# Routing with standing weights, values projected first, and head 0's scores beside the projection of queries and keys

### What is the reference?

```python
    def _L1_ffn_ref(x, W_qkv, b_qkv, W_gate, b_gate, A, B_lora, W_proj, b_proj):
        ...
        b, s, d = x.shape
        n_exp, rank = (A.shape[0], A.shape[1])
        scaling = ALPHA / rank
        head_dim = d // H
        scale = head_dim ** (-0.5)
        t = b * s
        x_flat = x.reshape(t, d)
        qkv_base = x @ W_qkv.T + b_qkv
        logits = x_flat @ W_gate.T + b_gate
        router_probs = jax.nn.softmax(logits, axis=-1)
        top_k_weights, top_k_indices = jax.lax.top_k(router_probs, TOP_K)
        a_down = jnp.einsum('td,nrd->tnr', x_flat, A)
        expert_out = jnp.einsum('tnr,nor->tno', a_down, B_lora) * scaling
        dispatch = jnp.zeros((t, n_exp), x.dtype).at[jnp.arange(t)[:, None], top_k_indices].add(top_k_weights)
        sparse_out = jnp.einsum('tno,tn->to', expert_out, dispatch)
        qkv = qkv_base + sparse_out.reshape(b, s, 3 * d)
        qkv = qkv.reshape(b, s, 3, H, head_dim).transpose(2, 0, 3, 1, 4)
        q, k, v = (qkv[0], qkv[1], qkv[2])
        attn = jax.nn.softmax(jnp.einsum('bhqd,bhkd->bhqk', q, k) * scale, axis=-1)
        out = jnp.einsum('bhqk,bhkd->bhqd', attn, v)
        out = out.transpose(0, 2, 1, 3).reshape(b, s, d)
        return out @ W_proj.T + b_proj
    ...
    x = x + _L1_ffn_ref(_layernorm(x, axis=-1)[None], ...)[0]
```

### Which lines change?

Routing now holds the gate and low-rank weights stationary and moves the tokens, in three pieces of 432, 424 and 424 columns: the gate first (8 output rows), then the low-rank rows (128 output rows). The logits are turned back to tokens for the choice of experts; the dispatch weights are turned to rows, spread over the 16 ranks by a product with a 0/1 matrix, and multiplied onto the low-rank rows, which are split straight into the seventh feature block. The phase that turned them goes. Values are projected before queries and keys. Queries and keys come in alternating blocks; in the same phase the values are scaled and split, head 0 is loaded back after the third block, and one score tile of head 0 follows each of the pieces 13 to 22, its maximum, shift and shift rows made there too. The attention starts with head 1's score tiles; heads 1 and 2 are loaded at its start.

```diff
+def route_phase(nc, f_hi, f_lo, w_gate_t, b_gate, a_t, ident):
...
-        W = NE1 + P
+        W, THIRDS = NE1 + P, [(0, 432), (432, 424), (856, 424)]
...
-                for t in range(NT):
+                def product(to, c, w0, w1):
                     for kb in range(KB):
                         for a, b in ((0, 0), (0, 1), (1, 0)):
-                            last = pe.matmul(tile(t, 0, W), f[a][:, kb, t * P:(t + 1) * P], w[b][:, kb, :],
-                                             start=t % 3 == 0 and kb == 0 and (a, b) == (0, 0), stop=True,
-                                             skip_group_check=True)
-                last.then_inc(multiplied, 1)
+                            last = pe.matmul(to[0:w1 - w0, c, 0:THIRDS[c][1]], w[a][:, kb, w0:w1], f[b][:, kb, cols(c)],
+                                             start=kb == 0 and (a, b) == (0, 0), stop=kb == KB - 1 and a == 1)
+                    return last
+                pe.wait_ge(split, 2)
+                for c in range(3):
+                    product(narrow, c, 0, NE1).then_inc(gated, 1)
+                product(wide, 0, NE1, W).then_inc(downed, 1)
+                pe.wait_ge(gate_s, 3)
+                for t in range(NT):
+                    last = pe.transpose(turned[:, t, :], gate[:, t * P:(t + 1) * P], ident[0:NE1, 0:NE1])
+                last.then_inc(turned_s, 1)
+                for c in (1, 2):
+                    product(wide, c, NE1, W).then_inc(downed, 1)
+                pe.wait_ge(dispatch_s, 1)
+                for t in range(NT):
+                    last = pe.transpose(narrow[0:NE1, t // 4, t % 4 * P:(t % 4 + 1) * P], dispatch[:, t, :], ident[:, :])
+                last.then_inc(rows_turned, 1)
+                pe.wait_ge(rows_s, 3)
+                pe.wait_ge(spread_s, 1)
+                for c in range(3):
+                    pe.matmul(narrow[:, c, 0:THIRDS[c][1]], spread[:, :, :].rearrange("p e r -> p (e r)"), dispatch_rows[:, cols(c)],
+                              start=True, stop=True).then_inc(broad_s, 1)
...
+                for c in range(3):
+                    act.wait_ge(gated, c + 1)
+                    act.activation(gate[:, cols(c)], narrow[0:NE1, c, 0:THIRDS[c][1]], ACT.Identity, bias=bias[:, 0:1])\
+                        .then_inc(gate_s, 1)
...
+                act.wait_ge(rows_turned, 1)
+                for c, n in enumerate((4, 4, 2)):
+                    act.activation(dispatch_rows[:, 4 * c * P:(4 * c + n) * P], narrow[0:NE1, c, 0:n * P], ACT.Copy)\
+                        .then_inc(rows_s, 1)
+                for c in range(3):
+                    act.wait_ge(down_s, c + 1)
+                    act.activation(f_hi[:, KB, cols(c)], down[:, cols(c)], ACT.Copy).then_inc(hi_s, 1)
...
-                s.done(v.scalar_tensor_tensor(out=dispatch[:, :, :], in0=second[:, :, :], scalar=LORA_SCALE,
-                                              in1=probs[:, :, :], op0=ALU.mult, op1=ALU.mult))
-                s.wait()
-                for t in range(NT):
-                    s.done(v.tensor_tensor(down[:, t, :].rearrange("p (n r) -> p n r", r=RANK),
-                                           tile(t, NE1, W).rearrange("p (n r) -> p n r", r=RANK),
-                                           dispatch[:, t, :].unsqueeze(2).to_broadcast([P, NE1, RANK]), ALU.mult))
-def queries_keys_phase(nc, f_hi, f_lo, w_t, b_lora, b_qkv, qk_dram):
+                v.scalar_tensor_tensor(out=dispatch[:, :, :], in0=second[:, :, :], scalar=LORA_SCALE,
+                                       in1=probs[:, :, :], op0=ALU.mult, op1=ALU.mult).then_inc(dispatch_s, 1)
+                for c in range(3):
+                    v.wait_ge(downed, c + 1)
+                    v.tensor_copy(down[:, cols(c)], wide[:, c, 0:THIRDS[c][1]]).then_inc(copied, 1)
+                for c in range(3):
+                    v.wait_ge(copied, c + 1)
+                    v.wait_ge(broad_s, c + 1)
+                    v.tensor_tensor(down[:, cols(c)], down[:, cols(c)], narrow[:, c, 0:THIRDS[c][1]], ALU.mult).then_inc(down_s, 1)
+                for c in range(3):
+                    v.wait_ge(hi_s, c + 1)
+                    v.tensor_tensor(f_lo[:, KB, cols(c)], down[:, cols(c)], f_hi[:, KB, cols(c)].bitcast(F32), ALU.subtract)
...
+                    rows = slice(j // 2 * P, (j // 2 + 1) * P)
+                    sp.dma_start(qk_dram[j % 2 * 2, rows, :], hi[:, j % 2, :].bitcast(F32)).then_inc(stored[j % 2], 16)
+                    sp.dma_start(qk_dram[j % 2 * 2 + 1, rows, :], lo[:, j % 2, :].bitcast(F32))\
                         .then_inc(stored[j % 2], 16)
+                    if j == 2:
+                        sp.wait_ge(stored[0], 32)
+                        sp.wait_ge(stored[1], 32)
+                        sp.wait_ge(blank_s, 2)
+                        for dest, source in head_loads(head0, qk_dram, 0):
+                            sp.dma_start(dest.bitcast(F32), source).then_inc(head_in, 16)
+                    if j == 9:
+                        sp.wait_ge(rows_s, 1)
+                        sp.wait_ge(ones_s, 1)
+                        for k in range(2):
+                            sp.dma_start(q_shift[HC + k:HC + k + 1, :].rearrange("a (t p) -> a t p", p=P).bitcast(F32),
+                                         shift_rows[k * NT:(k + 1) * NT, :].bitcast(F32)).then_inc(shift_in, 16)
+                sp.wait_ge(shift_in, 32)
                 for k in range(2):
                     sp.wait_ge(stored[k], QB // 2 * 32)
+            @block.gpsimd
+            def _(pool):
+                pool.memset(k_ones[HC:P, :].bitcast(F32), 0.0).then_inc(blank_s, 1)
+                pool.memset(q_shift[HC:P, :].bitcast(F32), 0.0).then_inc(blank_s, 1)
+                pool.wait_ge(blank_s, 2)
+                pool.memset(k_ones[HC:HC + 2, :].bitcast(F32), 1.0).then_inc(ones_s, 1)
...
+                def beside(i):
+                    t = i - SCORE0
+                    if i == 2:
+                        pe.wait_ge(v_spread, 1)
+                        pe.matmul(turned[:, :], spread[:, :], ident[:, :], start=True, stop=True).then_inc(v_turned, 1)
+                    if t == 0:
+                        pe.wait_ge(head_in, 8 * 16)
+                    if 0 <= t < NT:
+                        if t:
+                            pe.wait_ge(most_s, t)
+                        at = slice(t * P, (t + 1) * P)
+                        for c, (k0, wide) in enumerate(KEYS_AT):
+                            pe.matmul(banks[:, c, 0:wide], q_both[:, at], k_twice[:, k0:k0 + wide], start=True, stop=False)
+                            last = pe.matmul(banks[:, c, 0:wide], q_both[:, at], k_low[:, k0:k0 + wide], start=False, stop=True)
+                        last.then_inc(scored, 1)
+                    if t == NT + 1:
+                        pe.wait_ge(shift_s, 2)
+                        pe.transpose(turned[0:2 * NT, :], shift[:, :, :].rearrange("p k t -> p (k t)"), ident[:, :])\
+                            .then_inc(shift_turned, 1)
...
                         last.then_inc(multiplied, 1)
+                        beside(i)
...
+                        if V0 <= i < V0 + NT:
+                            act.wait_ge(v_s, 7)
+                            t = i - V0
+                            act.activation(values[:, t, :, 0:HC], v_rows[:, t, :].rearrange("p (h c) -> p h c", c=HC), ACT.Copy,
+                                           scale=v_scale[:, 0:1]).then_inc(v_hi_s, 1)
...
+                def beside(i):
+                    t = i - SCORE0 - 1
+                    if i == 1:
+                        v.tensor_reduce(v_top[:, :], v_most[:, :], AXX, ALU.max).then_inc(v_s, 1)
+                        v.wait_ge(v_s, 1)
+                        v.tensor_scalar(spread[:, :], ident[:, :], 0.0, v_top[:, 0:1], ALU.mult, ALU.add).then_inc(v_spread, 1)
+                    if i == 4:
+                        v.wait_ge(v_turned, 1)
+                        v.tensor_reduce(v_top[:, :], turned[:, :], AXX, ALU.max).then_inc(v_s, 1)
+                        v.wait_ge(v_s, 2)
+                        power_below(v, v_s, 2, v_top[:, :], v_power[:, :], v_scale[:, :])
+                        v.memset(values[:, :, :, HC:LOW], 1.0).then_inc(v_s, 1)
+                    if V0 < i <= V0 + NT:
+                        u = i - V0 - 1
+                        v.wait_ge(v_hi_s, u + 1)
+                        v.scalar_tensor_tensor(out=values[:, u, :, LOW:VW],
+                                               in0=v_rows[:, u, :].rearrange("p (h c) -> p h c", c=HC),
+                                               scalar=v_scale[:, 0:1], in1=values[:, u, :, 0:HC],
+                                               op0=ALU.mult, op1=ALU.subtract).then_inc(v_lo_s, 1)
+                    if 0 <= t < NT:
+                        v.wait_ge(scored, t + 1)
+                        v.tensor_reduce(least[:, t:t + 1], banks[:, :, :].rearrange("p b c -> p (b c)")[:, 0:N], AXX, ALU.max,
```

(178 more changed lines are left out.)

61 lines of the change are left out of this document (13 added, 48 removed).

### What did one profiled run look like?

How to read it: one execution, slowest core, us unless ns; L and a number is a source line. 1 busy time by engine, 2 the same in 40 slices (tenths; PEclk the granted TensorE clock), 3 DMA queues, 4 the chain that set the end, 5 groups by cost and what they waited for, 6 DMA issues and landing times. The chain is left out here.

```text
span 4602.5 us, 70007 instructions
## 1 busy us (share of the span) xinstructions
PE 4120.5 (90%) x26991; PEld 2730.3 (59%) x26991; DVE 2336.2 (51%) x4570; ACT 1140.7 (25%) x2194; POOL 180.8 (4%) x223
## 2 busy tenths in 40 slices
PE   3995999999997899999999798799798859879997
PEld 2663555555555455555555588347544458757777
DVE  8985433333335433333333445668843833367774
ACT  5651111101101111111111221104411412047772
POOL 0000000000000000000000000000000000022220
PEclk9997999999998999999999899899999959989999
DMA  3771211121211111111111110422142114143322
GB/s 91 160 158 49 80 51 33 50 54 55 55 54 66 47 54 52 54 53 53 51 53 23 56 42 3 156 51 85 42 132 76 46 51 136 65 92 71 71 48 92
DMA packets 309786, 312.17 MB, mean 68 GB/s; under 512 B 174819, under 2 KB 265643, under 8 KB 309342
## 3 DMA queue, kind: packets, MB, share of 16 engines
q1 hardware_dynamic: 290286, 246.74, 20.0%
q0 software_dynamic: 10528, 52.71, 3.2%
q10 hardware_dynamic: 8656, 8.25, 0.5%
HBM read 239.31 MB, written 68.20 MB: 67 GB/s over the span
## 5 line engine op out<-in xcount | busy, mean ns | idle before, releaser
L1031 PE MATMUL rgcn_sums<-rgcn_counts,x_part 128*128 128x512 f16 (+1 forms) x5760 | 1022.5, 340 | 5.7 <-issue 5.3
L1031 PEld LDWEIGHTS rgcn_sums<-rgcn_counts,x_part 128*128 128x128 f16 x5760 | 560.7, 98 | 459.2 <-issue 7.6
L1003 PE MATMUL rgcn_prod<-w_hi,rgcn_m_hi 128*128 128x384 f16 x2160 | 707.0, 327 | 27.3 <-DVE rows L1117 27.3
L1003 PE MATMUL rgcn_prod<-w_lo,rgcn_m_hi 128*128 128x384 f16 x2160 | 707.1, 327 | 0.0
L1003 PE MATMUL rgcn_prod<-w_hi,rgcn_m_lo 128*128 128x384 f16 x2160 | 706.8, 327 | 0.0
L1065 ACT ACTIVATE rgcn_m_hi<-rgcn_mean 128x512 f16<-128x512 f32 (+1 forms) x324 | 173.0, 551 | 1503.8 <-DVE rgcn_mean L1106 1399.6
L1117 DVE SCALAR_TENSOR_TENSOR rows<-rgcn_prod,rgcn_unscale,rows 128x384 f32<-128x384 f32 x360 | 221.9, 617 | 561.5 <-PE rgcn_prod L1003 561.5
L1106 DVE TENSOR_TENSOR rgcn_mean<-rgcn_sums,rgcn_inv 128x512 f32<-128x512 f32 (+1 forms) x288 | 161.0, 587 | 643.0 <-PE rgcn_sums L1031 633.0
L1003 PEld LDWEIGHTS rgcn_prod<-w_hi,rgcn_m_hi 128*128 128x128 f16 x2160 | 211.8, 98 | 169.7 <-DVE rows L1117 28.9
L1003 PEld LDWEIGHTS rgcn_prod<-w_hi,rgcn_m_lo 128*128 128x128 f16 x2160 | 211.8, 98 | 140.7 <-issue 1.7
L1003 PEld LDWEIGHTS rgcn_prod<-w_lo,rgcn_m_hi 128*128 128x128 f16 x2160 | 211.8, 98 | 140.8 <-issue 1.4
(11 more groups left out here) (454 smaller groups left out, 6867.5 us busy)
## 6 DMA issues: line engine op xcount, KB each, us to landing
w_raw<-gnn_w POOLq DMA_DIRECT2D x18, 2304.0 KB, 9.3
rgcn_counts<-edge_counts SPq DMA_DIRECT2D x320, 128.0 KB, 2.1
edge_counts<-adj_stage SPq DMA_DIRECT2D x80, 320.0 KB, 3.2
proj_none<-no_edge SPq DMA_DIRECT2D x20, 640.0 KB, 4.1
experts_raw<-L_ffn_W SPq DMA_DIRECT2D x8, 1152.0 KB, 5.6
rgcn_counts<-edge_counts SPq DMA_DIRECT2D x160, 56.5 KB, 1.8
rgcn_inv<-inverse_degrees POOLq DMA_DIRECT2D x32, 256.0 KB, 8.7
attn_qk<-qk_hi SPq DMA_DIRECT2D x12, 640.0 KB, 3.0
```

The source lines that it names most:

```text
L1003: last = pe.matmul(prod[h][:, 0:HD], a[k][:, f, at], b[w_k][:, f, half(h)], start=f == 0 and b is w_hi and a is m_hi, stop=f == KB - 1 and ...
L1031: last = pe.matmul(sums[f][:, 0:width(c)], part[:, s, f * P:(f + 1) * P], counts[:, s % CS, 0:width(c)], start=s == 0 and part is x_hi, st ...
```

### What were the times without the change?

| | |
|---|---|
| median of 3 runs | 4598.72 us (4594.43 to 4602.05) |
| profiled execution | 4604.09 us |
| span of its profile | 4602.5 us |
| PE (TensorE) busy | 4120.5 us, 90% |
| DVE (VectorE) busy | 2336.2 us, 51% |
| ACT (ScalarE) busy | 1140.7 us, 25% |
| DMA | 312.17 MB, 68 GB/s on average |

### Faster or slower?

About level: a run takes 0.48% more time than it did.

The changed kernel takes 4621.28 us (median of 5 runs, 4619.90 to 4623.92), the kernel before 4599.98 us beside it (5 runs, 4594.43 to 4602.33). The ratio is 1.0048, 95% interval 1.0033 to 1.0062: slower by 21 us.

What follows compares the result with a forecast made beforehand. TensorE was taken to bound these stages. The terms -22 + 3 - 26 + 11.5 + 33 were summed to 0, plus 11 us for clock and load, giving 4610 us, 8 in 10 between 4591 and 4628.

Steps and rivals of the forecast that it cites:

- Routing with its weights standing: Routing stage: 108 matmuls of about 427 columns, an estimated 17 us in place of 39, so -22 us.
- Stage boundaries and the longer tail of the routing: Turn phase goes; transposes, broadcast product and copies behind the dispatch come in, with reordered stage boundaries whose load waits remain: +3 us.
- Head 0's ten tiles out of the attention: Attention's start: head 0's ten score tiles leave the attention, -26 us.
- The same tiles' matmuls beside queries and keys: Queries and keys stage: ten score tiles of 2,500 columns, 1.15 us each on TensorE, +11.5 us.
- The nine waits: Queries and keys stage: TensorE idles 2.8 to 5 us at nine tiles for VectorE's row maximum, 33 us in all.
- The rival: Queries and keys: clock holds, load hides, VectorE's share of the wait is half; ends at 4583 us; faster given 0.16.
- Head 0's load in a busy DMA queue: Head 0's load goes into a busy DMA queue, +3 us.
- The clock in the idle stretches: Idle TensorE stretches from the waits lower the clock, as at the attention's start, which ran at 0.73: +8 us.

### Why was the prediction right, and the term that was too small?

The main cause: in the stage that projects queries and keys, TensorE, which runs in order, waited nine times for a row maximum that VectorE took only after it had evicted the product just finished. The waits are 31.4 us in the trace, and the idle stretches cost another 18 us or so through the clock. With the maximum taken one piece sooner, all work unchanged, the kernel took 4573.8 us, against 4621.3 us as changed and 4597.6 us before (4600.0 us in the series in which the changed kernel was timed).

The prediction's terms, one by one:

- Routing with its weights standing: 22 us less until the logits are there. Right. From the first matmul to VectorE's first read of the logits it was 38.7 us (3722.78 to 3761.48) and is 16.5 us (3718.23 to 3734.76).
- Stage boundaries and the longer tail of the routing: 3 us more. Near in the sum, 4.4 us: the gaps from the logits to the first projection, between the projections, and from the last of them to the first score tile were 24.9 + 18.9 + 16.9 = 60.7 us and are 32.8 + 9.2 + 23.1 = 65.1 us. The prediction did not price the three apart; they moved by 6 to 10 us each, one of them down, so that the sum came out this near is partly luck. With routing and order alone the kernel took 4582.4 us, 15 us less than before.
- Head 0's ten tiles out of the attention: 26 us less. Right: they took 26.2 us in the kernel before, the attention starts with head 1's now, and from there to the end of the kernel it is 526.9 us before and 526.8 us after.
- The same tiles' matmuls beside queries and keys: 11.5 us. It fits: with the maximum taken sooner, which leaves hardly anything but this work, the stage takes 170 us where it took 152 us in the kernel before: these 11.5 us, 2.2 us for head 0's load, 1.3 us of waits, and some 3 us more.
- The nine waits: 33 us. Measured 31.4 us. The chain was read off the two programs: VectorE's turn for the maximum of tile t-1 stands behind its eviction of product i, and TensorE asks for that maximum right after product i. The four steps named in the prediction add up to 4.0 us, less than the 5 us that it gave as the longest wait. The longest, 4.74 us, has a fifth, the low part of the next block's weights, 1.09 us, and in the last four waits there is no value tile to split; the mean came out at 3.5 us, near the forecast 3.7. The rival was that VectorE's share of the wait is only half as long, the clock holds and the load hides (4583 us): the share was as long as forecast, and no matmul of the next product starts in the 4.74 us of the longest wait. The Trainium skill says of matmuls that they stay in program order and that only weight loads are pulled ahead ("TensorE: Matmul & The Clock Gate", Step-by-step: what each phase is for); the trace agrees.
- Head 0's load in a busy DMA queue: 3 us. Measured 2.0 us.
- The clock in the idle stretches: 8 us. This is the term that was mis-sized; about 18 us were measured. TensorE is busy for 183.6 us in the stage (62.2 + 67.6 + 53.8). In the kernel before it was 151.6 us (72.92 us in the window of the earlier trace rows that begins at 3865, and ahead of it the 78.65 us that the line below gives behind the window and its length), and the tiles add 11.5, so 20.5 us are over. With the maximum taken sooner the same 819 matmuls keep TensorE busy for 165.7 us: 17.9 of the 20.5 us go with the waits. The other 2.6 us stay without them; what they are was not followed up.

```profile
3786.00:3865.00 79.00, 78.65 (x387) 65.52 (x388) 27.07 (x42) 15.15 (x24) 0.00 (x0) 0.98 0.38 119
```

The granted clock of the tiles' stretch is 0.79, with the waits removed 0.97. With the gaps kept, but filled with matmuls that nobody reads, it was 0.98 and the kernel took 4603.5 us, 17.8 us less. The Trainium skill describes, for another kernel, a clock that swings between its two levels where TensorE idles often between groups of matmuls ("TensorE: Matmul & The Clock Gate", A second HAM failure mode: psum-queue depth-cycling); this trace agrees, 0.79 against 0.98 with the same waits filled.

The sum by these measures is -22.2 + 4.4 - 26.2 + 11.5 + 31.4 + 2.0 + 17.9 + 2.6 = +21.4 us, the measured difference 21.3 us. The spans of the two profiles differ by 17.2 us only, because the kernel before reached routing 4.6 us later in its profile (3722.78 against 3718.23); from there to the end they differ by 21.8 us. Forecast were 4610 us in a range of 4591 to 4628; its terms without the load and the clock add up to -0.5 us, which it wrote as 0. Nearly all of the miss of 11 us is the clock.

So the gains were real, and worth some 24 us with one index put right; as changed, they were given back in a new wait and the clock behind it.

### What carries over to other kernels?

When work is slipped between the steps of a pipeline, follow both in-order programs step by step and ask, for each wait that is added, behind which instruction of the other engine its answer stands: a result asked for right after product i must not stand behind the eviction of product i. A distance of one step between producer and asker can be all that is missing, and costs no work. Price the idle stretches of TensorE twice, for their length and for the clock of what follows: here 31 us of waits brought some 18 us more.

### What did the runs show of the hardware that was not expected?

- All nine waits of 2.5 to 4.7 us in the changed kernel were followed by the half clock, but not always at once. The fourth to the tenth score tile began with a matmul of 0.79 or 0.80 us. Behind a wait of 3.50 us the second tile ran at the full clock, and the product after it began at the half; behind 3.48 us the third began with 0.55 us and went on with 0.63. In the kernel before, gaps of 0.90 us between head 0's tiles were mostly followed by a matmul of 0.50 us, but ahead of the seventh tile by one of 0.80. In the changed kernel again, the wait of 2.0 us ahead of the first tile was not followed by the half clock. The length of one gap alone does not tell which level the next tile gets.
- A matmul with only 8 output rows took the same time per moving column as one with 128 (0.19 us for 424 columns, both at the full clock), and the clock rose under it: 54 of 424 to 432 columns in 12 us at a mean clock of 0.84. The old routing, with 136 moving columns behind each weight load of 128 columns, was busy for 38.2 of 39.0 us and stayed at 0.50. The new low-rank product has the same weight loads, with 424 to 432 moving columns behind each, and ran at 1.00. A busy share near 100% in the profile does not mean the full clock.
